# Attention block with two layer norms and a mixing layer: a slot's matrix work in six groups of one array shape, one exponential a unit, merged transfers

## The chip, the cores and the metric

The kernel runs on one core of one Trainium2 chip, in float32. The metric is the device time of one execution in microseconds, the median of several runs. TensorE multiplies matrices, ScalarE applies functions and copies out of PSUM, VectorE and GpSimd work elementwise, SyncE issues all the DMAs.

## The reference, cut to what matters

x has the shape (8, 512, 128). The batch is a loop of eight, one after the other.

```python
def _L0_attn_ref(tokens, norm_w, Wq, Wkv, Wout, q_gamma, k_gamma):      # QH, H, DH = 16, 8, 64
    x = _rmsnorm(tokens, norm_w)
    q = (x @ Wq) ...; k, v = (x @ Wkv) ...                                # heads
    q = _mh_rmsnorm(q, q_gamma); k = _mh_rmsnorm(k, k_gamma)              # l2norm over 64, scaled
    sim = jnp.einsum('bhgid,bhjd->bhgij', q, k)                           # g = 2 queries a key head
    sim = jnp.tanh(sim / 50.0) * 50.0
    sim = jnp.where(causal, neg, sim * DH ** (-0.5))
    attn = jax.nn.softmax(sim, axis=-1)
    return jnp.einsum('bhgij,bhjd->bhid', attn, v)... @ Wout              # summed over g

x = L0_attn_tokens
x = x + _layernorm(_L0_attn_ref(_layernorm(x), ...))
x = x + _layernorm(_L0_ffn_ref(_layernorm(x), ...))      # FFT, one sparse matrix, inverse FFT, bias
```

The second part is linear, so the kernel makes one 128x128 matrix `mix` of it at the start. The last einsum drops the group index, so the two query groups of a key head are added.

## The kernel before

**Tiling.** A batch is 512 tokens. Eight key heads make four pairs, a pair has two units (g = 0, 1), a unit is two heads with the same g on the two halves of the 128 partitions. Scores are computed with keys on the partitions, as causal strips: a unit is cut into parts u = 0, 1, 2 of 512, 384 and 256+128 columns for each of the two heads. ScalarE takes tanh from PSUM (`tanh`, L656) into `prob`, the exponential runs in place on SBUF (`exp`, L663, in two parts of 1792 and 768 columns), GpSimd zeroes the diagonal blocks (`mask`, L780, four instructions a unit), VectorE adds the key blocks into `p_sum` (`sums`, L944 to L949).

**A slot.** The body runs over b = 0..7 and, in it, over the pairs i = 0..3. Slot i of batch b computes the scores of pair i and, beside them, finishes pair i-1, weighs pair i-2, prepares pair i of batch b+1 (its projections into `raw`) and does a piece of the epilogue of batches b-1 and b-2. The stages `prep` (b <= 6), `post` (b >= 1), `late` (b >= 2) and `ahead` (b <= 5) say which of these exist. Each engine has its program written out by hand in the order in which it runs; they meet at semaphores only.

**TensorE in a slot** (L515 to L565): scores of two parts, `values` of the even unit of pair i-1, two parts, `project` (three 128x512 products), `denominators` of pair i-1, two parts, `values` of the odd unit, and what the slot has besides: values' projections and mixing (slot 0), sums of squares and output projection (slot 1), values' projections (slot 2), sums of squares, x1 transpose and token transpose (slot 3). The array shapes differ: scores have 64 rows a head (two heads side by side), values 64 columns a head, denominators and squares 32 columns (four side by side), projections and transposes use the whole array.

**Denominators.** `denominators` (L418) gives sums over the keys in a PSUM bank; VectorE's `invert` (L955) takes the reciprocal into `rden`; SyncE stores it to `den_rows` in DRAM and reads it back broadcast over 64 partitions into `spread` (`spread_den`, L242, four transfers of 128 KB); VectorE's `weigh` (L966) multiplies `acc` by it, which also frees `acc` for the values of the next pair. The inverse norms of queries and keys go the same way: squares by ScalarE (L621), `sum_squares`, `inverse_norms` on VectorE (16 small steps a batch half, L905 to L919), `store_norms` (four transfers), `spread_norms` (six transfers for a pair), `normalize`.

**Banks.** Everything but scores and `acc` shares two PSUM banks in turn, by the list `bank_sequence` (L47). A use waits (`vacant`) until the use two places before it has been copied out (`copied`). In slot 3 the list reads den, ssq, x1T, xT: the token transpose (L323) waits for the copy of ssq, which is the first step of `inverse_norms` (L905) at the beginning of the next slot on VectorE.

**Lines.** Names in the rows: `bank<-xT,w_c` L336 is `project`, `bank<-w_c,xT` L344 the values' projection, `bank<-sq,mark` L356 the sums of squares, `score<-raw` L379 scores, `acc<-prob,vs` L397 values, L418 denominators, `bank<-w_out,late` L428 the output projection, L436 x1 transpose, L443 mixing, `raw<-bank` L611, `vs<-bank` L627, `og<-acc,spread` L974 the weighing. A float32 product appears as two records, so "x6" is three products.

## Time and profile before

| what | value |
|---|---|
| median of 3 runs | 655.64 us (654.46 to 656.15) |
| the profiled execution | 656.39 us, of it the span 654.4 us |
| TensorE matmul busy | 570.9 us (87%) |
| ScalarE busy | 444.0 us (68%) |
| VectorE busy | 428.9 us (66%) |
| GpSimd busy | 219.1 us (33%) |
| mean granted TensorE clock | 0.952 of full speed |
| batch 3 (257.74 to 332.56 us) | 74.82 us |

The span runs from the first to the last instruction on the core; some 2 us of the execution lie outside it. Times in rows are from the span's start. Busy shares are means over start, eight batches and end. The granted clock is given as a share of 2.4 GHz; the lower level is 0.5.

### The profile page before, as it was taken

How to read it: one execution, taken by the hardware profiler on the slowest of the kernel's cores; microseconds unless marked ns; L12 is line 12 of the kernel's file. 1: busy time of each engine (PE TensorE's matmuls, PEld its weight loads, DVE VectorE, ACT ScalarE, POOL GpSimd, SP SyncE). 2: the span in 40 equal slices, each digit the busy share in tenths (PEclk: the TensorE clock that was granted, in tenths of full speed). 3: DMA queues.
4: the chain of work that ended last, by engine and by line, in shares of the span. 5: the costliest groups of instructions: out<-in, count | busy, mean ns of one | idle time of the engine just before them, and what ended most of it. 6: DMA issues, size and time to landing. Idle time of an engine off the chain costs nothing.

```text
span 654.4 us, 12294 instructions
## 1 busy us (share of the span) xinstructions
PE 570.9 (87%) x4591; PEld 308.3 (47%) x4591; DVE 428.9 (66%) x1002; ACT 444.0 (68%) x516; POOL 219.1 (33%) x381
## 2 busy tenths in 40 slices
PE   6789887999699986999879987999869998688794
PEld 4345433464344633464435634456434644345363
DVE  2365745776766876578756776568755686756756
ACT  3678765868578674868758775786848686565630
POOL 2215212244323541254413532234412243223413
PEclk9899988999989997999989999899979998899898
DMA  4123122313222142412332142122423122231111
GB/s 149 39 93 117 58 84 80 121 37 124 64 72 85 50 135 70 118 53 68 105 97 86 39 141 62 55 85 62 122 53 122 50 71 84 70 114 38 53 53 33
DMA packets 46004, 52.58 MB, mean 80 GB/s; under 512 B 7025, under 2 KB 25338, under 8 KB 45946
## 3 DMA queue, kind: packets, MB, share of 16 engines
q1 hardware_dynamic: 45946, 51.81, 26.1%
q8 instruction: 36, 0.59, 0.4%
q14 instruction: 22, 0.18, 0.1%
HBM read 47.26 MB, written 4.52 MB: 79 GB/s over the span
## 4 chain that ended last, share of the span: by engine, by line
PE 37%; DMA 20%; DVE 18%; SPq 10%; ACT 6%; issue 5%; POOL 3%; DVEq 0%; POOLq 0%; ACTq 0%
DMA spread<-den_rows 12%; PE score L379 11%; PE acc L397 9%; PE bank L336 6%; DMA den_rows<-rden 6%; SPq L276 4%; SPq L254 4%; ACT prob L663 3%; POOL prob L780 2%; ACT prob L656 2%; DVE og L974 2%; PE bank L418 2%; DVE raw L931 2%; DVE rden L955 2%; PE bank L344 2%
## 5 line engine op out<-in xcount | busy, mean ns | idle before, releaser
L780 POOL TENSOR_SCALAR_AFFINE_SELECT prob<-prob 128x256 f32<-128x256 f32 x256 | 138.5, 574 | 361.1 <-ACT prob L663 361.0
L656 ACT ACTIVATE prob<-score 128x768 f32<-128x768 f32 (+1 forms) x192 | 161.4, 880 | 61.8 <-PE score L379 59.8
L379 PE MATMUL score<-raw 64*128 64x512 f32 (+3 forms) x1024 | 175.1, 473 | 2.2 <-ACT prob L656 1.3
L397 PE MATMUL acc<-prob,vs 128*64 128x512 f32 (+3 forms) x1024 | 158.4, 453 | 19.4 <-DVE og L974 19.4
L663 ACT ACTIVATE prob<-prob 128x1792 f32<-128x1792 f32 (+1 forms) x128 | 155.5, 1268 | 0.0
L397 PEld LDWEIGHTS acc<-prob,vs 128*64 128x64 f32 x1024 | 69.8, 141 | 116.5 <-issue 76.2
L379 PEld LDWEIGHTS score<-raw 64*128 64x128 f32 x1024 | 90.1, 196 | 54.9 <-issue 40.4
L944 DVE TENSOR_TENSOR p_sum<-prob 128x768 f32<-128x768 f32 x64 | 69.2, 1081 | 63.1 <-POOL prob L780 62.8
L974 DVE TENSOR_TENSOR og<-acc,spread 128x512 f32<-128x512 f32 x64 | 43.7, 688 | 87.9 <-DMA spread<-den_rows 86.7
L336 PE MATMUL bank<-xT,w_c 128*128 128x512 f32 x192 | 95.2, 626 | 1.8 <-ACT raw L611 1.8
L611 ACT COPY raw<-bank 128x512 f32<-128x512 f32 x96 | 56.0, 586 | 26.1 <-PE bank L336 25.6
L336 PEld LDWEIGHTS bank<-xT,w_c 128*128 128x128 f32 x192 | 31.1, 189 | 62.8 <-issue 37.0
L947 DVE TENSOR_TENSOR p_sum<-p_sum,prob 128x512 f32<-128x512 f32 x64 | 44.6, 697 | 18.9 <-POOL prob L780 18.5
L621 ACT ACTIVATE sq<-raw 128x1536 f32<-128x1536 f32 x32 | 47.3, 1478 | 0.3
L931 DVE SCALAR_TENSOR_TENSOR raw<-raw,gain,scale 128x512 f32<-128x512 f32 x64 | 45.5, 752 | 0.0
L955 DVE RECIPROCAL rden<-bank 128x128 f32<-128x128 f32 x32 | 30.5, 952 | 11.4 <-PE bank L418 11.1
L753 POOL TENSOR_TENSOR ln<-ln,minus_half 128x4 f32<-128x4 f32 x29 | 36.3, 1251 | 2.4
L323 PE MATMUL bank<-ident,xin 128*128 128x128 f32 x32 | 7.1, 360 | 29.5 <-DVE ssg L905 29.5
L344 PE MATMUL bank<-w_c,xT 128*128 128x512 f32 x64 | 31.7, 618 | 0.9 <-ACT vs L627 0.9
L602 ACT COPY xT<-bank 128x512 f32<-128x512 f32 x8 | 4.7, 585 | 40.5 <-PE bank L323 40.5
L751 POOL TENSOR_SCALAR ln<-ln 128x4 f32<-128x4 f32 x29 | 9.9, 342 | 59.7 <-DVE ln L883 58.6
L949 DVE TENSOR_TENSOR p_sum<-p_sum,prob 128x256 f32<-128x256 f32 x64 | 27.3, 426 | 2.2
(113 smaller groups left out, 499.1 us busy)
## 6 DMA issues: line engine op xcount, KB each, us to landing
scale<-rn_rows SPq DMA_DIRECT2D x192, 128.0 KB, 2.9
spread<-den_rows SPq DMA_DIRECT2D x124, 128.0 KB, 3.2
xin<-in_L_attn_tokens_dram SPq DMA_DIRECT2D x8, 256.0 KB, 2.8
xres<-in_L_attn_tokens_dram SPq DMA_DIRECT2D x8, 256.0 KB, 3.9
den_rows<-rden SPq DMA_DIRECT2D x31, 64.0 KB, 1.6
out_dram<-res SPq DMA_DIRECT2D x7, 256.0 KB, 3.1
rn_rows<-rn SPq DMA_DIRECT2D x64, 6.0 KB
prob<-in_L_attn_Wkv_dram SPq DMA_DIRECT2D x2, 256.0 KB, 3.4
```

Of the source, the lines that this page charges most:

```text
L336: pe.matmul(bank_of(*use)[:], w_c[:, (3 * i + k) * P:(3 * i + k + 1) * P], xT[:], start=True, stop=True).then_inc(written(*use)[0], 1)
L344: pe.matmul(bank_of("v", m, t)[:], xT[:, t * P:(t + 1) * P], w_c[:, QK:], start=True, stop=True)\
L379: mm = pe.matmul(s[:, h, at:at + N - j * P], kq[rows, 0, j * P:(j + 1) * P], kq[rows, 1 + g, j * P:N], start=True, stop=True)
L397: mm = pe.matmul(acc[h * DH:(h + 1) * DH, g, j * P:N], vs[j][b % V_BUFS][:, head * DH:(head + 1) * DH], prob[q % P_BUFS][:, P_AT[j][h]:P_A ...
L611: act.copy(raw[n % RAW_BUFS][:, k, :], bank_of("pj", m, i, k)[:]).then_inc(copied("pj", m, i, k)[0], 1)
L621: act.activation(sq[i % 2][:], raw[n % RAW_BUFS][:], ACT.Square).then_inc(sq_done, 1)
L656: act.activation(prob[q % P_BUFS][:, at:at + 2 * w].rearrange("p (g n) -> p g n", g=2), score[(UNITS * k + u) % 2][:, :, 0:w], ACT.Tanh).t ...
L663: act.activation(prob[q % P_BUFS][:, part], prob[q % P_BUFS][:, part], ACT.Exp, scale=SOFTCLAMP * DH ** -0.5).then_inc(exp_done, 1)
L780: gp.affine_select(out=blk, in_=blk, compare_op=ALU.is_ge, fill=0.0, base=0, pattern=[[0, 2], [1, P]], channel_multiplier=-1).then_inc(mas ...
L931: ve.scalar_tensor_tensor(out=kq[:, 1 + g, :], in0=kq[:, 1 + g, :], scalar=gain[:, g * PAIRS + i:g * PAIRS + i + 1], in1=by[:, 1 + g, :], ...
L944: ve.tensor_tensor(s[:], first, second, ALU.add).then_inc(sum_done, 1)
L974: ve.tensor_tensor(og[g][:], acc[:, g, :], spread[g][:], ALU.mult).then_inc(og_done, 1)
```

## The change

It touches all five engines, since they share one order of work.

- **TensorE**: the slot becomes scores (two parts), whole-array work (projections and all that the slot has besides, new function `beside`), scores, both units' values, scores, denominators with the sums of squares. Work has moved between slots: x1 transpose to slot 0 a batch later, mixing and values' projections to slots 1 and 3, output projection to slot 2. In the last batch (no `prep`) the denominators stand ahead of the last scores and the values behind them.
- **ScalarE**: copies of the projections stand between the first tanh parts, the slot's other copies follow, and only then the exponential of the pair before's odd unit (before: ahead of all copies). One instruction over 2560 columns takes the place of two; the masks wait for all of it.
- **VectorE**: `invert` opens the slot and `weigh` of the same pair follows in it, with the slot's statistics or inverse norms between (before: `weigh` a slot later, ahead of everything). Pieces of the epilogue close slots 1 and 2 as before.
- **SyncE**: `spread` is one tensor, filled by two transfers of 256 KB; `scale` by two in place of six for a pair; `store_norms` is one of 64 KB in place of four of 6 KB. Storing and spreading the denominators of pairs 2 and 3 stand at the head of the next batch.
- Row order in `pick`, `mark`, `den_rows` and `rn_rows` follows from this and costs no instruction.

```diff
@@ bank_sequence: the order of bank uses in slot i of batch b
             if i == 0:
-                uses += [("den", b - 1, PAIRS - 1)] * (b >= 1) + [("v", nb, 0), ("v", nb, 1)] * prep
-                uses += [("mix", b)] * (b >= 1)
+                uses += [("x1T", b - 2)] * (b >= 2) + [("bias",)] * (b == 1) + [("den", b - 1, PAIRS - 1)] * (b >= 1)
             elif i == 1:
-                uses += [("den", b, 0)] + [("ssq", nb, 0)] * prep + [("op", b)] * (b >= 1)
+                uses += [("v", nb, 0), ("v", nb, 1)] * prep + [("mix", b - 2)] * (b >= 2)
+                uses += [("den", b, 0)] + [("ssq", nb, 0)] * prep
             elif i == 2:
-                uses += [("den", b, 1)] + [("v", nb, 2), ("v", nb, 3)] * prep
+                uses += [("op", b - 1)] * (b >= 1) + [("center",)] * (b == 0) + [("den", b, 1)]
             else:
-                uses += [("den", b, 2)] + [("ssq", nb, 1)] * prep + [("x1T", b)] + [("xT", b + 2)] * (b <= B - 3)
+                uses += [("v", nb, 2), ("v", nb, 3)] * prep + [("xT", b + 2)] * (b <= B - 3)
+                uses += [("den", b, 2)] + [("ssq", nb, 1)] * prep
...
@@ SyncE
-                for g in range(G):
-                    wait(sp, og_done, G * n + g - 1)
-                    for h in range(2):
-                        sp.dma_start(spread[g][h * DH:(h + 1) * DH, :],
-                                     den_of[g, h:h + 1, 0:N].broadcast_to([DH, N])).then_inc(spread_done[g], 16)
+                wait(sp, og_done, G * n)
+                for h in range(2):
+                    src = den_of[h:h + 1, :, 0:N].broadcast_to([DH, G, N])
+                    sp.dma_start(spread[h * DH:(h + 1) * DH, :, :], src).then_inc(spread_done, 16)
...
-                for t in range(T):
-                    sp.dma_start(rn_rows[:, t, :], rn[t * TILE_C:t * TILE_C + RN_ROWS, :]).then_inc(rn_stored, 16)
+                sp.dma_start(rn_rows.rearrange("r t n -> t r n"), rn[:]).then_inc(rn_stored, 16)
...
@@ TensorE, the slot
                     scores(b, i, 0, 0)
                     scores(b, i, 0, 1)
-                    if i >= 1:
-                        values(b, G * i - 2)
...
+                    beside(b, i, post, late, prep, ahead)
                     scores(b, i, 0, 2)
                     scores(b, i, 1, 0)
                     if prep:
-                        project(nb, i)
-                    if i >= 1:
+                        values_of_pair(b, i, post)
+                    elif i >= 1:
                         denominators(b, i - 1)
...
+                    if not prep:
+                        values_of_pair(b, i, post)
+                    elif i >= 1:
                         denominators(b, i - 1)
                     elif post:
                         denominators(p, PAIRS - 1)
...
+                    if prep and i % 2 == 1:
+                        sum_squares(nb, i // 2)
...
@@ ScalarE
-                for part in (slice(0, P_TOP), slice(P_TOP, P_LEN)):
-                    act.activation(prob[q % P_BUFS][:, part], prob[q % P_BUFS][:, part], ACT.Exp,
-                                   scale=SOFTCLAMP * DH ** -0.5).then_inc(exp_done, 1)
+                act.activation(prob[q % P_BUFS][:], prob[q % P_BUFS][:], ACT.Exp, scale=SOFTCLAMP * DH ** -0.5)\
+                   .then_inc(exp_done, 1)
...
@@ GpSimd, mask
-                    if part in (0, 2):
-                        wait(gp, exp_done, 2 * q + 1 + part // 2)
+                    if part == 0:
+                        wait(gp, exp_done, q + 1)
...
@@ VectorE, the slot
-                    if i >= 2:
-                        weigh(b, i - 2)
-                    elif post:
-                        weigh(p, i + 2)
+                    if prep or i == 0:
+                        if i >= 2:
+                            invert(b, i - 2)
+                        elif post:
+                            invert(p, i + 2)
...
+                    if prep:
+                        if i >= 2:
+                            weigh(b, i - 2)
+                        elif post:
+                            weigh(p, i + 2)
                     if i >= 1:
                         sums(b, G * i - 1)
```

The order of instructions shows it. **TensorE, batch 3**, the end of slot 1 before, from its three projections on (`raw` scores, `late` the output of attention):

```order
L336 MATMUL bank<-xT,w_c 128x512 x3
L418 MATMUL bank<-prob,pick 32x128 x4
L418 MATMUL bank<-p_sum,pick 32x128 x12
L379 MATMUL score<-raw 128x384 x2
L379 MATMUL score<-raw 128x256 x2
L379 MATMUL score<-raw 128x128 x2
L397 MATMUL acc<-prob,vs_0 64x512 x2
L397 MATMUL acc<-prob,vs_0 64x384 x2
L397 MATMUL acc<-prob,vs_0 64x256 x2
L397 MATMUL acc<-prob,vs_0 64x128 x2
L356 MATMUL bank<-sq,mark 32x128 x24
L428 MATMUL bank<-w_out,late 128x128 x16
```

and after, from the last scores of slot 1 into slot 2:

```order
L390 MATMUL score<-raw 128x384 x2
L390 MATMUL score<-raw 128x256 x2
L390 MATMUL score<-raw 128x128 x2
L429 MATMUL bank<-prob,pick 32x128 x4
L429 MATMUL bank<-p_sum,pick 32x128 x12
L367 MATMUL bank<-sq,mark 32x128 x24
L390 MATMUL score<-raw 128x512 x2
L390 MATMUL score<-raw 128x384 x2
L347 MATMUL bank<-xT,w_c 128x512 x3
L439 MATMUL bank<-w_out,late 128x128 x16
```

The denominators have moved to the end of the slot, directly ahead of the squares; the output projection has moved behind the next slot's first scores and projections.

**VectorE, batch 3, slot 1**, before (`og`, `late` are the weighing, `ln` the token statistics, `raw` the normalization, `rden` the reciprocal):

```order
L974 TENSOR_TENSOR og<-acc,spread 128x512 x2
L980 TENSOR_TENSOR late<-og 128x512
L880 BN_STATS ln_0<-xin 128x6 x4
L883 BN_AGGR ln_1<-ln_0 128x2 x4
L944 TENSOR_TENSOR p_sum<-prob 128x768
L947 TENSOR_TENSOR p_sum<-p_sum,prob 128x2x256
L949 TENSOR_TENSOR p_sum<-p_sum,prob 128x2x128
L929 TENSOR_TENSOR raw<-raw,scale 128x512
L931 SCALAR_TENSOR_TENSOR raw<-raw,gain,scale 128x512 x2
L955 RECIPROCAL rden<-bank 128x128
```

and after:

```order
L980 RECIPROCAL rden<-bank 128x128
L905 BN_STATS ln_0<-xin 128x6 x4
L908 BN_AGGR ln_1<-ln_0 128x2 x4
L999 TENSOR_TENSOR og<-acc,spread 128x512 x2
L1005 TENSOR_TENSOR late<-og 128x512
L969 TENSOR_TENSOR p_sum<-prob 128x768
L972 TENSOR_TENSOR p_sum<-p_sum,prob 128x2x256
L974 TENSOR_TENSOR p_sum<-p_sum,prob 128x2x128
L954 TENSOR_TENSOR raw<-raw,scale 128x512
L956 SCALAR_TENSOR_TENSOR raw<-raw,gain,scale 128x512 x2
```

The reciprocal has moved from the tenth place to the first, and the weighing behind it now waits for this same reciprocal's way through DRAM.

**ScalarE, batch 3, slot 1**, before (`prob<-score` tanh, `prob<-prob` exponential):

```order
L656 ACTIVATE prob<-score 128x1024
L656 ACTIVATE prob<-score 128x768
L663 ACTIVATE prob<-prob 128x1792
L663 ACTIVATE prob<-prob 128x768
L656 ACTIVATE prob<-score 128x768
L656 ACTIVATE prob<-score 128x1024
L611 COPY raw<-bank 128x512 x3
L663 ACTIVATE prob<-prob 128x1792
L663 ACTIVATE prob<-prob 128x768
L621 ACTIVATE sq<-raw 128x1536
L656 ACTIVATE prob<-score 128x768 x2
L632 COPY attn<-bank 128x512
```

and after:

```order
L680 ACTIVATE prob<-score 128x1024
L635 COPY raw<-bank 128x512 x2
L680 ACTIVATE prob<-score 128x768
L635 COPY raw<-bank 128x512
L651 COPY vs_0<-bank 128x512 x2
L661 COPY res<-bank 128x512
L686 ACTIVATE prob<-prob 128x2560
L645 ACTIVATE sq<-raw 128x1536
L680 ACTIVATE prob<-score 128x768
L680 ACTIVATE prob<-score 128x1024
L686 ACTIVATE prob<-prob 128x2560
```

The first exponential of the slot has moved behind the three projection copies and the slot's other copies.

## Rows read from the trace of the kernel before

**Rows 1.** The waits over the run: engine, line, waited for, us, times, longest.
```profile
PE bank L323 <- DVE ssg L905: 29.5, 6, 5.5
```
**Rows 2.** Stretches: batch 0, batches 1 to 6, batch 3, last batch and end.
```profile
35.95:106.64 70.69, 59.39 (x467) 30.07 (x467) 43.56 (x93) 50.53 (x59) 19.51 (x34) 0.98 0.26 84
106.64:558.26 451.62, 413.81 (x3351) 218.66 (x3350) 310.47 (x707) 330.72 (x383) 160.39 (x256) 0.95 0.28 83
257.74:332.56 74.82, 68.36 (x562) 36.16 (x561) 52.60 (x122) 55.12 (x64) 27.98 (x44) 0.98 0.30 86
558.26:654.40 96.14, 72.03 (x609) 45.22 (x608) 63.80 (x160) 45.61 (x51) 30.78 (x56) 0.92 0.19 58
```
**Rows 3.** TensorE's timeline, slot 3 of batch 3: start, us, what, idle before.
```profile
309.64 1.77 PE L379 MATMUL score<-raw 64*128 64x512 f32 x8
312.73 2.38 PE L397 MATMUL acc<-prob,vs 128*64 128x512 f32 x16 [1.31 <-DVE og L974]
315.03 1.78 PE L379 MATMUL score<-raw 64*128 64x256 f32 x12
316.75 2.98 PE L336 MATMUL bank<-xT,w_c 128*128 128x512 f32 x6
319.98 0.43 PE L418 MATMUL bank<-prob,pick 128*32 128x128 f32 x8 [0.25 <-DVE p_sum L949]
...
320.99 1.57 PE L379 MATMUL score<-raw 64*128 64x384 f32 x12
...
324.79 1.52 PE L356 MATMUL bank<-sq,mark 128*32 128x128 f32 x48
...
331.80 0.83 PE L323 MATMUL bank<-ident,xin 128*128 128x128 f32 x4 [4.91 <-DVE ssg L905]
332.56 3.22 PE L379 MATMUL score<-raw 64*128 64x512 f32 x8
```
**Rows 4.** ScalarE's timeline in the same slot.
```profile
310.88 1.73 ACT L656 ACTIVATE prob<-score 128x1024 f32<-128x1024 f32 x2 [0.49 <-PE score L379]
...
319.77 0.59 ACT L611 COPY raw<-bank 128x512 f32<-128x512 f32 x1 [0.41 <-PE bank L336]
320.25 2.43 ACT L663 ACTIVATE prob<-prob 128x1792 f32<-128x1792 f32 x2
322.58 1.47 ACT L621 ACTIVATE sq<-raw 128x1536 f32<-128x1536 f32 x1
```
**Rows 5.** Timelines of VectorE (slots 1 and 3, batch 3) and of GpSimd (last row).
```profile
289.88 1.17 DVE L1001 SCALAR_TENSOR_TENSOR res<-res,ln,bias_all 128x128 f32<-128x128 f32 x4
...
292.35 0.69 DVE L974 TENSOR_TENSOR og<-acc,spread 128x512 f32<-128x512 f32 x1
...
321.77 0.95 DVE L955 RECIPROCAL rden<-bank 128x128 f32<-128x128 f32 x1
...
325.06 0.42 DVE L949 TENSOR_TENSOR p_sum<-p_sum,prob 128x256 f32<-128x256 f32 x1
327.93 0.69 DVE L974 TENSOR_TENSOR og<-acc,spread 128x512 f32<-128x512 f32 x1 [2.45 <-DMA spread<-den_rows]
330.04 0.69 DVE L974 TENSOR_TENSOR og<-acc,spread 128x512 f32<-128x512 f32 x1 [1.41 <-DMA spread<-den_rows]
...
331.37 0.28 DVE L905 TENSOR_SCALAR ssg<-bank 128x128 f32<-128x128 f32 x1
...
335.08 0.29 DVE L919 SCALAR_TENSOR_TENSOR rn<-yxx,rn 128x128 f32<-128x128 f32 x1
...
322.02 2.21 POOL L780 TENSOR_SCALAR_AFFINE_SELECT prob<-prob 128x256 f32<-128x256 f32 x4 [1.69 <-ACT prob L663]
```
**Rows 6.** The DMA queue of SyncE in slot 3: issue start, time of issuing.
```profile
322.74 0.33 SPq L249 DMA_DIRECT2D den_rows<-rden  x1
324.31 2.37 SPq L254 DMA_DIRECT2D spread<-den_rows  x4
```
**Rows 7.** TensorE's timeline in the last batch, after a longer gap.
```profile
612.04 4.02 PE L397 MATMUL acc<-prob,vs 128*64 128x512 f32 x16 [2.39 <-DVE og L974]
```

More of the change, by code:

```diff
@@ L126, in build @@
         rden = sb("rden", [P, P])
-        spread = [sb(f"spread{i}", [P, N]) for i in range(G)]
+        spread = sb("spread", [P, G, N])
         og = [sb(f"og{i}", [P, N]) for i in range(G)]
@@ L174, in build @@
         mask_done = sem("mask_done"); sum_done = sem("sum_done"); av_done = sem("av_done")
-        rden_stored = sem("rden_stored"); spread_done = [sem(f"spread{g}_done") for g in range(G)]
+        rden_stored = sem("rden_stored"); spread_done = sem("spread_done")
         og_done = sem("og_done"); o_done = sem("o_done")
@@ L513, in last_mixing, with beside, values_of_pair @@
                 mm.then_inc(last_mix, 1)
+            def beside(b, i, post, late, prep, ahead):
+                p, nb = b - 1, b + 1
+                if prep:
+                    project(nb, i)
+                if i == 0:
+                    if late:
+                        x1_transpose(b - 2)
+                    elif post:
+                        setup_bias()
+                    else:
+                        setup_mix()
+                elif i == 1:
+                    if prep:
+                        project_values(nb, (0, 1))
+                    if late:
+                        mixing(b - 2)
+                elif i == 2:
+                    if post:
+                        out_project(p)
+                    else:
+                        setup_center()
+                else:
+                    if prep:
+                        project_values(nb, (2, 3))
+                    if ahead:
+                        token_transpose(b + 2)
+            def values_of_pair(b, i, post):
+                if i >= 1:
+                    values(b, G * i - 2)
+                    values(b, G * i - 1)
+                elif post:
+                    values(b - 1, UN - 2)
+                    values(b - 1, UN - 1)
+                else:
+                    setup_mix2()
             def iteration(b, par, post, late, prep, ahead):
@@ L581, in _ @@
             batches(iteration)
[L582 removed]
+            x1_transpose(B - 2)
+            mixing(B - 2)
             last_warm(LAST_WARM)
@@ L717, in _ @@
                 wait(act, og_done, UN * B - G)
-                act.copy(spread[g][:], score[1][:, g, :]).then_inc(last_spread, 1)
+                act.copy(spread[:, g, :], score[1][:, g, :]).then_inc(last_spread, 1)
             for half in range(2):
@@ L906, in inverse_norms @@
                 wait(ve, *copied(*use))
-                wait(ve, rn_stored, 64 * chain)
+                wait(ve, rn_stored, 16 * chain)
                 then(ve.tensor_scalar(ssh[:], ssg[:], -0.5, None, ALU.mult))
@@ L995, in x1_stats, with mix_out @@
                 stats(2, p, lambda t: x1[p % 2][:, t, :])
-            def mix_out(b, p):
+            def mix_out(p):
                 wait(ve, rs_done[2], p + 1)
-                wait(ve, *copied("mix", b))
+                wait(ve, *copied("mix", p))
                 for t in range(T):
```

267 lines of the change are left out of this document (127 added, 140 removed).

## The prediction

> **What bounds the kernel now.** I read the busy shares by stretch first, then TensorE's timeline of one batch, then the waits, then the other engines' timelines for the links between them. A batch has four slots, one for each pair of heads. The batch at 257.74 us takes 74.82 us and TensorE is busy in 68.36 of them [rows 2]; the reader is to see that TensorE is the bound wherever it doesn't wait. Its gaps sit in slot 3: 1.31 us for a free accumulator, and 4.91 us ahead of the token transpose, whose bank is the one that VectorE's first step of the inverse norms must empty [rows 3]. That wait comes in six batches, 29.5 us in all [rows 1], and each time the next score group runs at the lower clock level: 3.15 us to the next group in place of 1.70 [rows 3]. So a batch is 74.82 - 6.5 (the gaps) - 1.4 (the clock) = 66.9 us of pure work in order.
>
> **Lengths of TensorE's groups**, start to start or, the same, a group's duration less an overlap of 0.07: two score groups of 512+384 columns 1.70, of 384+512 1.72, of 768 columns 1.50, values of one unit 2.30, three projections 2.91, denominators 1.01, sums of squares 1.45 [rows 3]. 128 columns more cost 1.72-1.50 = 0.22 (0.215 in what follows). Taking the columns off leaves 0.15 for a values group (10 steps), 0.15 for denominators (4), 0.16 for squares (6), 0.2 for the score groups: what a boundary between groups costs. Before, a batch has 8+9+8+9 = 34 groups of one array shape, after it 24, so ten boundaries go: **2.3 us a batch** with projections near 0.33 (12 steps off 2.91), 1.5 if each were 0.15. Pure work after: every slot 1.70+2.91+1.72+(2.30+2.15)+1.50+1.01 = 13.3; slot 0 adds the x1 transpose 0.56 (0.76 to the next group [rows 3], less a boundary), slot 1 two value projections 1.72, mixing 0.86 and squares 1.29, slot 2 the output projection 3.44, slot 3 projections 1.72, transpose 0.56, squares 1.29. That gives 13.9, 17.2, 16.7, 16.9 = 64.7.
>
> **The token transpose** now asks for the bank of a values copy, which ScalarE makes within the group: its wait and the low clock behind it go. What is late next is the question; four links answer it. I count in us from a slot's start (its first scores).
>
> Link 1, ScalarE. The first tanh starts at 1.24 (310.88 against 309.64); the third projected chunk can be copied 3.02 after the projections begin [rows 3, 4], which is at 1.70. The second tanh now stands between copies two and three, so copy three runs 4.9 to 5.4 and whatever extras there are follow: the x1 copy in slot 0 (its exponential of the odd unit starts at 5.95), two v copies and the y copy in slot 1 (8.0), none in slot 2 (5.4), v, v, xT in slot 3 (7.65). Before, this exponential stood ahead of all copies. It takes 2.33 in two parts [rows 4]; as one I take 2.25 (between 2.13 and 2.33: at most one start-up goes).
>
> Link 2, GpSimd. Four masks take 2.2 [rows 5] and now start only when the whole exponential is done, not at its first part. So the second values group can start 2.25+0.1+2.3 = 4.65 after the exponential: 10.6, 12.7, 10.1, 12.3. TensorE would reach it at 9.15, 11.2, 12.0, 10.9. **New waits of 1.45, 1.5, 0 and 1.4.**
>
> Link 3, VectorE. The denominators are now inverted and weighed in one slot, the DMA round between them. Today: reciprocal 321.77 to 322.72, store issued at 322.74, spread issued 1.57 later, first two transfers usable 3.62 after that, all four 5.73 [rows 5, 6]. After: two transfers of twice the bytes. All in place not before 3.62 and not after 5.73; I take 4.2, nearer the first, as only two issues are left. Round: 0.02+1.57+4.2 = 5.8; the first weighing adds 0.7. Beside it lie 4.0 us of inverse norms in slots 0 and 2 (331.37 to 335.37 [rows 5]), 1.3 of token statistics in slot 1, some 3 of residual work in slot 3: hidden, as they are shorter than 5.8.
> The Trainium skill, DMA: Bandwidth & Descriptors, Anatomy of one DMA, has a transfer at about 2.0 us plus bytes over 436 GB/s, for another issue path. By it the second transfer would be in place at 0.6+2.6 = 3.2 and the time some 3 us lower. The trace is above the rule: its first two need 3.62, of which the rule explains 0.6+2.3.
>
> Link 4, the bank. The projections of slots 0 and 2 wait for the reciprocal of the slot before (those of slots 1 and 3 with their second chunk). VectorE reaches it after the sums of the even unit, which end 5.8 after that unit's exponential starts (2.25, 0.1, and 3.46 from first mask to last sum: 322.02 to 325.48 [rows 5]). That exponential follows the odd one by its 2.25, squares 1.37 and two tanh 1.6, both less an overlap of 0.1 [rows 4]: 5.2 (slot 2: 5.7 with the attention copy). Behind the sums come mix and statistics of y in slot 1, 2.47 (289.88 to 292.35 [rows 5]), and a like piece, 2.3, in slot 2.
>
> Put together, with S for the next slot's start: **slot 0** ends at 10.6+2.2+1.5+1.0 = 15.3; sums end at 5.95+5.2+5.8 = 17.0, S+1.7. **Slot 1**: reciprocal until S+2.7, chunk two waits 0.15; end 12.7+0.15+2.2+1.5+2.3 = 18.9; VectorE free at 8.0+0.15+5.2+5.8+2.5, so S+2.8. **Slot 2**: reciprocal until 3.8, the first chunk, wanted at 1.70, waits 2.1; weighing begins at 3.8+5.8, in time for TensorE at 9.8+2.1; end 18.8; VectorE free at 5.4+2.1+5.7+5.8+2.3, S+2.5. **Slot 3**: reciprocal until 3.5, chunk two, wanted at 2.7, waits 0.8; first weighing done at 3.5+5.8+0.7 = 10.0 against 9.4; masks until 13.1; end 19.1; sums end S+0.3, so slot 0 waits for no bank, and its weighing (1.3+5.8+0.7 = 7.8, against 6.9) costs 0.9 that the masks would cost anyway. Sum 72.1, of it 7.4 waits: **2.7 less than 74.8**. The large gain of the transpose is mostly handed back.
>
> **Whole run**, against the profiled 656.4 (span 654.4; median of the runs 655.64). Batches 1 to 6 take 451.6, 75.3 each [rows 2]. After: batch 1 70.4 (no mixing yet), four of 72.1, batch 6 71.7 (no token transpose): 430.5, so -21.1. Batch 0, 70.7 now: with no denominators at first and no epilogue its slots come to 11.6+17.9+15.1+18.3 = 62.9, so -7.8. Last batch and end, 96.1 [rows 2]: it has values at each slot's end, so the DMA round spans two slots as now; slots are 16.4, 16, 16 against 49.6 for three; the denominators ahead of the last values let the reciprocal run beside these: 2.0; -3.2. Sum 656.4-32.1 = 624.3. The batches 1 to 6 average more than the 74.82 from which my links come, although the last has no token wait: without it the other five stand some 1.4 higher. Such scatter I have not counted; I add 1.0 for each of seven, and take off 0.8 for the median: **631**.
>
> Nothing for the rest: scale transfers 192 to 64 and norm stores 64 to 16 leave SyncE's queue sooner, but SyncE waits there anyway; a norm store now moves 64 KB, wanted a slot later. Fewer issues ahead of a den store: 0 to 0.5 us a slot, inside the range.
>
> **Rivals.**
> (a) VectorE isn't late: the sums of the even unit end 2 us sooner than I think, or banks come free at once. The bank waits cost 0.15+2.1+0.8 a batch; without them 631-21 = 610. For: VectorE has idle time (52.6 busy of 74.8 [rows 2]). Against: its chain is made of waits for GpSimd.
> (b) The round is long: transfers twice as large are usable at 5.73. Slot 0 +1.0, slot 1 +0.1, slot 3 +0.6: 1.7 a batch, 631+12 = 643. Alike if boundaries are worth nothing, which would be the change not doing what it says: 2.3 a batch, 647. Both: 659. For: the bytes are the same 512 KB.
> (c) Slower, by the clock. Instead of one gap of 5 us a batch there are four or five of 0.2 to 2.2. Behind a gap of 2.39 a values group took 4.02 in place of 2.37 [rows 7]; behind 1.31 it took 2.38 [rows 3]. If new gaps are as long as that one, each costs 1.65. It decides from 15 of the 28 slots on (25/1.65); with all, 631+46 = 677. Against: my gaps are shorter than 2.39, and those ahead of the second values group stand right behind dense work.
>
> **How the numbers follow.** Forecast case (619 to 643) 0.52; (a) 0.15 (600 to 618); (b) 0.20 (643 to 657, of it 0.02 within 0.3% of 655.6); (c) 0.13 (above 655, of it 0.01 within). A difference under 0.3% can't be told from none. Range 608 to 655: it leaves out (c) and the lower third of (a). Faster 0.86, same 0.03, slower 0.11.
>
> **What would show it.** Right: the token transpose without idle time; TensorE waiting ahead of the second values group for GpSimd (1 to 2 us in slots 0, 1, 3); about 2 us ahead of slot 2's first projection for the reciprocal; values group pairs of 4.45; spread usable near 4.2 after issue; 64 exponentials of 2.3. Wrong: og waiting over 7 us after the reciprocal (b); no wait at the projections (a); score or values groups at twice their length in most slots (c). The forecast falls if a batch takes under 69 or over 75 us.

## The result: 2.8% slower, and the profile after

The changed kernel takes 674.54 us (median of 4 runs, 670.85 to 677.61) against 655.89 before, a ratio of 1.0278 (95% interval 1.0211 to 1.0344). The forecast was 631. The profiled execution took 670.85 us, with a span of 668.9.

The same stretches as in [rows 2] (from, to, length, then busy time and instructions of PE, PEld, DVE, ACT and POOL, granted clock, DMA share, GB/s), changed kernel:

```profile
36.29:106.40 70.11, 61.69 (x466) 31.15 (x466) 40.13 (x85) 50.17 (x53) 21.07 (x34) 0.93 0.34 78
106.40:568.13 461.73, 405.93 (x3350) 218.91 (x3346) 310.07 (x715) 321.43 (x334) 160.15 (x256) 0.97 0.33 82
260.86:338.77 77.91, 67.52 (x564) 36.81 (x560) 51.85 (x123) 53.81 (x56) 28.55 (x44) 0.98 0.32 84
568.13:668.90 100.77, 75.03 (x616) 48.47 (x612) 63.32 (x161) 44.70 (x42) 29.32 (x56) 0.87 0.23 57
```

Batch 0 keeps its length (70.1 for 70.7), batches 1 to 6 are 10.1 us longer in all, the last batch and the end 4.6. TensorE's largest waits over the run, which answer to [rows 1]:

```profile
PE acc L408 <- DVE og L999: 45.9, 20, 3.6
PE bank L429 <- DVE p_sum L974: 15.8, 4, 5.0
PE bank L347 <- DVE rden L980: 11.1, 8, 1.8
...
PE acc L408 <- POOL prob L805: 4.2, 4, 1.2
```

The 29.5 us of the token transpose are gone. In their place stand 45.9 us in which a values group waits for its accumulator, which the weighing (`og`) must read first; before, that wait came to 19.4 us. TensorE's timeline in slot 3 of batch 3 (as [rows 3]):

```profile
317.03 1.77 PE L390 MATMUL score<-raw 64*128 64x512 f32 x8
...
321.04 1.98 PE L347 MATMUL bank<-xT,w_c 128*128 128x512 f32 x4 [1.19 <-DVE rden L980]
...
325.00 0.60 PE L334 MATMUL bank<-ident,xin 128*128 128x128 f32 x4
325.52 1.78 PE L390 MATMUL score<-raw 64*128 64x256 f32 x12
330.50 4.53 PE L408 MATMUL acc<-prob,vs 128*64 128x512 f32 x32 [3.19 <-DVE og L999]
```

The token transpose runs without idle time, and one group of scores later TensorE stands still for 3.19 us. VectorE's rows of that slot (as [rows 5]) say for what:

```profile
320.03 0.95 DVE L980 RECIPROCAL rden<-bank 128x128 f32<-128x128 f32 x1
...
322.88 0.38 DVE L908 BATCH_NORM_AGGREGATE ln<-ln 128x2 f32<-128x6 f32 x4
329.75 1.29 DVE L999 TENSOR_TENSOR og<-acc,spread 128x512 f32<-128x512 f32 x2 [6.49 <-DMA spread<-den_rows]
```

And SyncE's queue (as [rows 6]; issue start, time of issuing), with slot 2's spread first and then slot 3:

```profile
303.40 1.25 SPq L259 DMA_DIRECT2D spread<-den_rows  x2
305.70 0.56 SPq L268 DMA_DIRECT2D rn_rows<-rn  x1
308.87 1.12 SPq L278 DMA_DIRECT2D scale<-rn_rows  x2
321.01 0.32 SPq L249 DMA_DIRECT2D den_rows<-rden  x1
322.57 1.25 SPq L259 DMA_DIRECT2D spread<-den_rows  x2
323.91 1.20 SPq L278 DMA_DIRECT2D scale<-rn_rows  x2
325.16 0.58 SPq L241 DMA_DIRECT2D out_dram<-res  x1
325.78 0.51 SPq L237 DMA_DIRECT2D xres<-in_L_attn_tokens_dram  x1
```

From issue to first weighing it is 329.75-322.57 = 7.18 us, and both weighings come in one piece (x2). In slot 2, where only a small store follows, the first weighing starts at 308.79, 5.39 us after the issue. Over batches 1 to 6 slots 0 and 2 show 5.3 to 5.8 us, slots 1 (the scales' 768 KB issued right behind) 6.4 to 6.7, slots 3 (the scales, the output store and two loads behind) 6.9 to 7.2. The profile's list of issues agrees (KB each, median us from issue to landing of a single transfer).

```profile
scale<-rn_rows SPq DMA_DIRECT2D x64, 384.0 KB, 5.6
spread<-den_rows SPq DMA_DIRECT2D x62, 256.0 KB, 4.5
```

Before, a spread transfer of 128 KB took 3.2 us and a scale transfer of 128 KB 2.9.

### The profile page after: what moved, and what is told of

Same layout as the page of the kernel before. It is cut to its first block and busy times, and to the rows that moved or that the text cites. A ratio compares the mean times of both kernels' runs of the same rounds, so it can differ in the third digit from the quotient of the medians.

```text
span 668.9 us, 12017 instructions
## 1 busy us (share of the span) xinstructions
PE 568.6 (85%) x4591; PEld 313.2 (47%) x4591; DVE 424.6 (63%) x1002; ACT 433.4 (65%) x452; POOL 219.0 (33%) x381
## 5 line engine op out<-in xcount | busy, mean ns | idle before, releaser
L805 POOL TENSOR_SCALAR_AFFINE_SELECT prob<-prob 128x256 f32<-128x256 f32 x256 | 145.7, 604 | 388.1 <-ACT prob L686 388.1
L408 PE MATMUL acc<-prob,vs 128*64 128x512 f32 (+3 forms) x1024 | 161.7, 471 | 50.1 <-DVE og L999 45.9
L390 PE MATMUL score<-raw 64*128 64x512 f32 (+3 forms) x1024 | 168.0, 457 | 3.5 <-ACT prob L680 2.6
L686 ACT ACTIVATE prob<-prob 128x2560 f32<-128x2560 f32 x64 | 150.9, 2357 | 0.0
L408 PEld LDWEIGHTS acc<-prob,vs 128*64 128x64 f32 x1024 | 74.6, 147 | 151.9 <-issue 74.9
L956 DVE SCALAR_TENSOR_TENSOR raw<-raw,gain,scale 128x512 f32<-128x512 f32 x64 | 49.7, 817 | 0.0
L778 POOL TENSOR_TENSOR ln<-ln,minus_half 128x4 f32<-128x4 f32 x29 | 31.8, 1098 | 2.4
L429 PE MATMUL bank<-p_sum,pick 128*32 128x128 f32 x768 | 28.8, 286 | 0.0
L429 PE MATMUL bank<-prob,pick 128*32 128x128 f32 x256 | 14.3, 298 | 15.8 <-DVE p_sum L974 15.8
L954 DVE TENSOR_TENSOR raw<-raw,scale 128x512 f32<-128x512 f32 x32 | 21.9, 685 | 8.8 <-DMA scale<-rn_rows 8.8
```

What stands on the lines that cost most here:

```text
L390: mm = pe.matmul(s[:, h, at:at + N - j * P], kq[rows, 0, j * P:(j + 1) * P], kq[rows, 1 + g, j * P:N], start=True, stop=True)
L408: mm = pe.matmul(acc[h * DH:(h + 1) * DH, g, j * P:N], vs[j][b % V_BUFS][:, head * DH:(head + 1) * DH], prob[q % P_BUFS][:, P_AT[j][h]:P_A ...
L429: mm = pe.matmul(bank_of(*use)[rows, 0:P], pick[:, t, :], src, start=(t == 0), stop=(t == T - 1))
L686: act.activation(prob[q % P_BUFS][:], prob[q % P_BUFS][:], ACT.Exp, scale=SOFTCLAMP * DH ** -0.5)\
L805: gp.affine_select(out=blk, in_=blk, compare_op=ALU.is_ge, fill=0.0, base=0, pattern=[[0, 2], [1, P]], channel_multiplier=-1).then_inc(mas ...
L956: ve.scalar_tensor_tensor(out=kq[:, 1 + g, :], in0=kq[:, 1 + g, :], scalar=gain[:, g * PAIRS + i:g * PAIRS + i + 1], in1=by[:, 1 + g, :], ...
```

## The experiments

The theory: the merged spread is what costs, since the first unit's weights now arrive with the last byte of all. Rivals: the new order itself; the merged transfers of the inverse norms; the low clock; the single exponential. All ratios below are against the kernel before.

### Taking the merging back, all of it and the spread alone

All transfers as before (against the changed kernel):

```diff
-                sp.dma_start(rn_rows.rearrange("r t n -> t r n"), rn[:]).then_inc(rn_stored, 16)
+                for t in range(T):
+                    sp.dma_start(rn_rows[:, t, :], rn[t * TILE_C:t * TILE_C + RN_ROWS, :]).then_inc(rn_stored, 16)
...
-                wait(sp, og_done, G * n)
-                for h in range(2):
-                    src = den_of[h:h + 1, :, 0:N].broadcast_to([DH, G, N])
-                    sp.dma_start(spread[h * DH:(h + 1) * DH, :, :], src).then_inc(spread_done, 16)
+                for g in range(G):
+                    wait(sp, og_done, G * n + g - 1)
+                    for h in range(2):
+                        sp.dma_start(spread[h * DH:(h + 1) * DH, g, :],
+                                     den_of[h:h + 1, g, 0:N].broadcast_to([DH, N])).then_inc(spread_done[g], 16)
```

(and six scale transfers a pair for two).

> The changed kernel with all its transfers as they were (spread in four of 128 KB with a semaphore a group, scale in six, norm stores in four); the order of work on every engine stays the changed one. Theory 1, the merged transfers make the round from reciprocal to weighing long (og starts 5.4 to 7.2 us after the spread is issued, where the first pair of small ones was usable after 3.6): the first weighing starts 1.8 to 3 us sooner in the slots that wait, 25 waits of some 1.5 us go, 640 to 655 us. Theory 2, the placing is what costs (reciprocal and weighing in one slot), whatever the transfers: the wait only moves from the first to the second group, 668 to 680 us.

Measured: 646.41 us, ratio 0.9854 (0.983 to 0.9879).

The last part of the diff alone, the norms' transfers left merged:

> The changed kernel with only the spread back in four transfers of 128 KB; scale (two of 384 KB a pair) and norm stores stay merged. Theory 1 in its narrow form (the size of the spread's own transfers counts): nearly all of the gain of the kernel with all old transfers, 645 to 658 us. Its wide form (big scale, token and residual transfers queued right behind share the engines with the spread): less than half of it, 660 to 672 us, og still late in slots 1 and 3. Theory 2: 668 to 680 us.

Measured: 645.34 us (643.18 to 648.21), ratio 0.9852 (0.9811 to 0.9893). Both runs lie in the range of the first theory. So the spread's cut explains 29 us of the changed kernel's time and the norms' merging nothing that shows. Its stretches, and then the waits that matter here:

```profile
36.65:100.71 64.06, 57.52 (x466) 29.81 (x467) 40.13 (x85) 50.15 (x53) 21.04 (x34) 1.00 0.35 85
100.71:541.77 441.06, 395.73 (x3351) 216.82 (x3347) 311.35 (x714) 321.21 (x334) 168.47 (x256) 1.00 0.34 86
541.77:642.30 100.53, 74.81 (x616) 48.31 (x612) 63.91 (x162) 44.67 (x42) 29.24 (x56) 0.87 0.21 57
```

```profile
PE acc L410 <- POOL prob L807: 29.7, 19, 1.9
PE bank L349 <- DVE rden L982: 15.9, 13, 1.8
...
PE acc L410 <- DVE og L1001: 3.6, 9, 1.1
```

In slot 3 of its batch 3 the spread is issued at 305.45; VectorE and TensorE:

```profile
302.90 0.95 DVE L982 RECIPROCAL rden<-bank 128x128 f32<-128x128 f32 x1
...
309.35 0.69 DVE L1001 TENSOR_TENSOR og<-acc,spread 128x512 f32<-128x512 f32 x1 [3.21 <-DMA spread<-den_rows]
311.02 0.69 DVE L1001 TENSOR_TENSOR og<-acc,spread 128x512 f32<-128x512 f32 x1 [0.98 <-DMA spread<-den_rows]
```

```profile
310.11 2.38 PE L410 MATMUL acc<-prob,vs 128*64 128x512 f32 x16
314.30 2.37 PE L410 MATMUL acc<-prob,vs 128*64 128x512 f32 x16 [1.81 <-POOL prob L807]
```

The first unit's weights are used 3.90 us after the issue, in time for TensorE, and the second's at 5.57; over the run it is 3.5 to 4.1, and 5.0 to 5.8 in nearly all slots. All 512 KB are thus in place about as late as in the merged form with nothing behind it (5.3 to 5.8): what the merging loses is the early half. The wait that is left is the one for the masks. The saving shows twice: TensorE is busy 554.6 us here and 568.6 in the changed kernel, for the same instructions, and idle 87.7 against 100.3. Of the 26.6 us between the two spans 14.0 are thus lower clock behind the gaps and 12.6 are idle time.

### The transfers behind the spread

```diff
                 wait(sp, norm_done, 3 * (n - 1))
+                if dens >= 0:
+                    wait(sp, spread_done, 32 * (dens + 1))
```

> The changed kernel with one wait added on SyncE's queue: the two reads of the inverse norms that follow the merged spread at once in slots 1 and 3 (768 KB) are issued only when the spread has landed. In the changed kernel a spread with nothing behind it was used 5.4 us after its issue and one with these reads behind it 6.4 to 7.2 us. Theory (the transfers issued behind take bandwidth from it): in slots 1 and 3 the first weighing starts 5.0 to 5.6 us after the issue, TensorE's waits for it fall from 45.9 us to 20 to 35, and the time to 650 to 664. Rival (the merged transfer is slow by itself, or what the scales lose by being late costs as much as it gains): 668 to 680.

Measured: 654.27 us (652.74 to 657.22), ratio 0.9976 (0.9945 to 1.0008). The first weighing now comes 5.2 to 5.8 us after the issue in nearly every slot (one of 6.06), and TensorE's wait for it falls to 31.0 us in 18 times. That is what the first theory expected. So of the 29 us some 20 come from the transfers queued behind the spread in slots 1 and 3, and some 9 from the first unit having to wait for the second's bytes (654.3 to 645.3). With four small transfers the same 768 KB follow too, in slot 3 of batch 3 issued at 307.91, 2.46 us after the spread (1.34 in the changed kernel), and there the second unit's weights are still used at 5.57 (5.0 to 5.8 in slots 1 and 3 of batches 1 to 6). So large transfers behind the spread are seen to cost time in the merged form only; whether that is because they follow sooner or because the spread's own pieces are larger wasn't separated.

### Two transfers, cut by unit

```diff
-                wait(sp, og_done, G * n)
-                for h in range(2):
-                    src = den_of[h:h + 1, :, 0:N].broadcast_to([DH, G, N])
-                    sp.dma_start(spread[h * DH:(h + 1) * DH, :, :], src).then_inc(spread_done, 16)
+                for g in range(G):
+                    wait(sp, og_done, G * n + g - 1)
+                    src = den_of[:, g, 0:N].rearrange("h (o n) -> h o n", o=1).broadcast_to([2, DH, N])
+                    sp.dma_start(spread[:, g, :], src).then_inc(spread_done[g], 16)
```

> The changed kernel with its merged spread cut the other way: still two transfers of 256 KB a slot, but one for each unit (all 128 partitions of spread[:, g]) with a semaphore of its own, the first unit's issued first; the inverse norms keep their merged stores and reads. Cut by half of the head pair, both transfers must land before the first weighing can start. Theory (what costs is that the first unit's weights come with the last byte of both, not the number or size of the transfers): the first weighing starts 3.7 to 4.5 us after the issue, 1 to 2.5 us before it does in the changed kernel, and the time is that of the four small transfers, 643 to 650 us, ratio 0.98 to 0.99. Rival (a transfer of 256 KB takes long by its own size, whatever it carries: 4.5 us in the changed kernel against 3.2 us for 128 KB): the first weighing starts 4.5 to 5.5 us after the issue and the time stays between 655 and 672.

Measured: 821.32 us, ratio 1.252 (1.2484 to 1.2556). Both theories missed. In one slot the issue is at 314.20, the weighings at 321.25 and 326.42, 7.05 and 12.2 us later, and until then SyncE issues beside them only one store of 64 KB, at 316.71. That stretch (columns as in the result's first table):

```profile
315.50:321.00 5.50, 3.87 (x20) 1.67 (x18) 1.08 (x4) 5.28 (x7) 0.18 (x1) 1.00 0.15 57
321.00:326.30 5.30, 3.81 (x16) 1.42 (x16) 0.69 (x1) 4.97 (x4) 1.57 (x5) 0.68 0.13 49
```

The DMA share is 0.13 to 0.15 of sixteen engines, two of sixteen, and 256 KB take 5.2 us: 49 to 57 GB/s, where the spread of the changed kernel ran at 164 to 199 GB/s (305.0 to 308.0, in pieces of half a microsecond). The source's first dimension is here the 2 halves; in all other forms it is the 64 partitions of a half. The Trainium skill, DMA: Bandwidth & Descriptors, Why a DMA increments its semaphore by 16 and not by 1, says that a transfer runs on the largest number of engines, up to 16, that divides the slowest dimension of both sides. By that rule this form gets two engines and the trace agrees (0.13 is 2/16). So this run doesn't tell whether an early half in 256 KB would do as well as in two of 128 KB; a form with the 64 rows first for both halves wasn't tried.

### The transfers in the kernel before

The same merging on the kernel before, all of it, then the spread alone, then the norms alone (the diffs are the change's own, with `store_den` and `spread_den` in one function as before):

> The kernel before with spread, scale and norm stores merged as in the change and nothing moved. Theory 1: the first weighing comes 1.5 to 3 us later in each slot, but values of the even unit stand one slot further from the reciprocal here, so only slot 3 and slot 0 grow: 660 to 675 us. Theory 2: transfers are not it, 650 to 658 us.

Measured: 705.74 us (705.29 to 707.78), ratio 1.0771 (1.0745 to 1.0797), far above what either theory gave.

> The kernel before with one part of the transfers' merging alone: the denominators' reciprocals are spread in two transfers of 256 KB a slot on one semaphore; inverse norms as before. All merged transfers together made the kernel before 50 us slower (705.7). Theory (the spread is the part that counts, as it was in the changed kernel, where giving back the four small ones took 29 us off and the norms' transfers nothing): 695 to 708 us. Rival (in the kernel before the merged norms count as well, since its token transposes wait behind the squares and these behind the exponentials, 31.5 us of waits there on the copy of the squares): 675 to 690, with the next run 15 to 30 us above the kernel before.

Measured: 696.7 us (691.26 to 696.89), ratio 1.0588 (1.0535 to 1.064).

> The kernel before with the other part alone: one store of the inverse norms for four, and two reads of 384 KB a pair for six of 128 KB; the denominators' spread as before. Theory: within 5 us of the kernel before (650 to 660), since the normalised rows are wanted long after they land. Rival (the merged reads, queued ahead of the reciprocals' store, hold the next round up, or the inverse norms' own chain is late): 670 to 685.

Measured: 655.04 us, ratio 0.9988 (0.9956 to 1.0019).

TensorE's waits in the first of these:

```profile
PE acc L393 <- DVE og L970: 58.9, 17, 5.2
PE bank L319 <- DVE ssg L901: 31.5, 6, 6.0
```

The spread is again the part that counts, 41 us here against 29 in the new order. Why the old order suffers more no experiment shows, but the waits suggest it. In the old order the wait for the accumulator grows from 19.4 us to 46.6 with the spread alone (58.9 with all), and little gets shorter for it: idle time grows from 83.5 to 107.1 us. In the new order it grows from 3.6 to 45.9, but the waits for the masks fall from 29.7 to 4.2, and idle time grows only from 87.7 to 100.3. The norms' transfers alone cost nothing, and another 9 us (696.7 to 705.7) when they stand behind a merged spread, which fits the run above: for pair 3 the first weighing then comes 6.6 to 7.0 us after the issue, against 5.4 to 6.1 with the spread alone.

### The order alone: squares behind the token transpose

In the kernel before, the transposes of slot 3 go ahead of the sums of squares, in TensorE's order and in the list of banks:

```diff
-                        if prep:
-                            sum_squares(nb, 1)
                         if post:
                             x1_transpose(b, p)
                         else:
                             setup_center()
                         if ahead:
                             token_transpose(b + 2)
+                        if prep:
+                            sum_squares(nb, 1)
```

> The kernel before with one exchange in slot 3: the sums of squares stand behind the x1 and token transposes, on TensorE and in the bank list, so that the token transpose asks for the bank of the denominators in place of that of the squares. If the wait of 29.5 us and the low clock behind it (six times 1.4 us) can be had without the rest of the change, 655.9 less up to 38, less what og makes of it (values now reached sooner): 618 to 635 us. If the next wait (weighing of the pair before, at 328.6 and 330.7 us in the trace of before) takes its place fully: 645 to 655 us.

Measured: 640.6 us (637.46 to 646.64), ratio 0.9783 (0.9722 to 0.9844), between the two expectations. The 29.5 us wait is gone; the waits for `og` rise from 19.4 to 28.5 us and those for the sums from 13.1 to 23.5, so 19.5 of it are handed back there, while TensorE's busy time falls from 570.9 to 560.2 us as the low clock behind the old wait goes. This small swap is worth about as much as the changed kernel's whole reordering with the small transfers (645.3; the two intervals overlap).

The run also prices what the grouping by array shape is worth. It has the 34 groups of one array shape of the kernel before, the changed order 24, and both have batches in which the granted clock is 1.00 throughout. One of each, this run first, then the changed kernel with four small transfers:

```profile
323.26:394.91 71.65, 66.75 (x564) 35.67 (x561) 52.58 (x122) 55.13 (x64) 28.02 (x44) 1.00 0.29 90
246.84:320.42 73.58, 66.14 (x565) 36.47 (x561) 52.14 (x123) 53.77 (x56) 29.33 (x44) 1.00 0.34 89
```

TensorE's busy time is 66.75 against 66.14 us: ten boundaries fewer save some 0.6 us a batch, and 5.6 us over the run (560.2 to 554.6, mean granted clock 0.977 in both).

### The exponential in one piece or two

On the changed kernel:

```diff
-                act.activation(prob[q % P_BUFS][:], prob[q % P_BUFS][:], ACT.Exp, scale=SOFTCLAMP * DH ** -0.5)\
-                   .then_inc(exp_done, 1)
+                for part in (slice(0, P_TOP), slice(P_TOP, P_LEN)):
+                    act.activation(prob[q % P_BUFS][:, part], prob[q % P_BUFS][:, part], ACT.Exp,
+                                   scale=SOFTCLAMP * DH ** -0.5).then_inc(exp_done, 1)
...
-                    if part == 0:
-                        wait(gp, exp_done, q + 1)
+                    if part in (0, 2):
+                        wait(gp, exp_done, 2 * q + 1 + part // 2)
```

> The changed kernel, merged transfers and all, with the exponentials in two parts again and masks that wait for one part each. Behind the four small transfers this took 15 us off (645.3 to 630.2). Theory (masks and weights of a slot are wanted by the same values groups; where the weights come last, masks that are early gain nothing, so the two prices don't add up): 664 to 672, 2 to 10 below the changed kernel. Rival (the prices are independent): 657 to 661.

Measured: 656.44 us (653.98 to 666.38), ratio 0.9999 (0.9964 to 1.0035). With the four small spread transfers besides:

> The changed kernel with the four small spread transfers, and besides each unit's exponential in two parts again, its masks waiting for one part each, as in the kernel before. With the four small transfers the largest wait left on TensorE was that of the second values group for the masks, 29.7 us in 19 waits. Theory (the single exponential behind the copies is what makes these masks late, by the 1.1 us that its first part would have been done earlier): 18 to 25 us of these waits go, 622 to 632 us. Rival (the waits move on: the second part's masks, the banks for the reciprocal, and 0.25 us more work on ScalarE in each of 64 units): 638 to 648, no better than the 645.3 of the four small transfers alone.

Measured: 630.2 us (628.93 to 630.26), ratio 0.9597 (0.9572 to 0.9623). Its waits:

```profile
PE bank L349 <- DVE rden L983: 18.1, 17, 2.8
PE bank L431 <- DVE p_sum L977: 13.1, 4, 4.2
PE acc L410 <- POOL prob L808: 11.2, 13, 1.2
```

The masks' wait falls from 29.7 to 11.2 us and the time by 15. With the late spread the same edit takes off 12.6 us by the spans (668.9 to 656.3) and 18 by the medians: the two prices add up, and the expectation that masks gain nothing where weights come last fell. Of the 12.6 us, 3.8 are shorter waits for `og` (45.9 to 42.1), 2.9 for the masks (4.2 to 1.3), 2.5 for the sums ahead of the denominators (15.8 to 13.3) and 3.3 less busy time for the same matmuls. The single exponential on the kernel before (the same diff the other way round):

> The kernel before with one exponential a unit of 2.35 us in place of two of 1.09 and 1.4 us, masks behind the whole; order and transfers as before. In the kernel before TensorE hardly waits for masks (the values group of a unit stands a third of a slot behind its exponential). Theory (a single exponential costs where its masks are wanted next, and is otherwise 0.15 us less work on ScalarE each): within 5 us of the kernel before, 648 to 660. Rival (the masks, 1.0 us later in each of 64 units, are late before too): 665 to 680.

Measured: 664.11 us (662.35 to 669.08), ratio 1.0138 (1.009 to 1.0186). It costs 8.5 us even in the old order, between the two expectations. One pass of 2.36 us (mean) leaves ScalarE 3.5 us less busy over the run (440.5 for 444.0), and GpSimd, whose first masks could start after the first part, waits for the whole.

Last, with small transfers and two parts, the odd unit's exponential of slots 1 and 3 moved ahead of the value copies:

```diff
                     if prep:
                         p_copy(nb, i, (2,))
+                    if i % 2:
+                        exp(b, G * i - 1)
```

> The four small spread transfers, exponentials in two parts, and the odd unit's exponential in slots 1 and 3 moved ahead of the value copies and the epilogue's or token's copy. Theory of the prediction's link 1 (what stands ahead of the exponential on ScalarE makes masks late in slots 1 and 3 by up to 3.4 us; 11 us of mask waits are left): 5 to 9 us below the 630.2 without this step, 621 to 625. Rival (the value copies are then 2.5 us later and so is the bank that the denominators want, so the reciprocal's round is later): 630 to 640.

Measured: 627.55 us (626.94 to 631.49), ratio 0.9547 (0.9497 to 0.9597). Between the two ranges that were expected, and its interval overlaps that of the run without the step (0.9572 to 0.9623), so nothing is shown for it. New waits of 10.6 and 8.8 us for the value copies' banks take the place of those for masks and for the reciprocal. Both versions beat both kernels, by some 4% against the kernel before.

The parts of the change, then: the order, with small spread transfers and exponentials in two parts, takes 25.6 us off (655.8 to 630.2), the single exponential gives back 15 (645.3), the merged spread 29 (674.5).

## Why the prediction was wrong

It said 631 (608 to 655), 0.86 for faster; it is 674.5 and slower. Of its rivals (c) gave slower, by another path; that its 677 lies near the measured time is luck.

**Link 3 failed: "All in place not before 3.62 and not after 5.73; I take 4.2".** It is 5.3 to 5.8 where nothing large follows and 6.4 to 7.2 in slots 1 and 3. From the reciprocal's end to the weighing it is 6.9 us or more in every slot of batches 1 to 6 and over 8 in slots 1 and 3; over 7 was the sign that the prediction named for its rival (b). Batch 3 takes 77.9 us, over the 75 at which it said that the forecast falls. Two things went wrong in it. The value inside the bounds was chosen by the number of issues; but the upper end was the time at which all 512 KB had landed before, and that was the nearer row for a semaphore that waits for all of them. And the upper end was no bound. The scales' 768 KB follow within 1.3 us of the spread's issue and are themselves issued in 1.2 (323.91 against 322.57); before they followed after 2.4 us and their six issues took 3.7. The prediction had put fewer issues at "Nothing for the rest". The first error costs 9 us, the second 20. Rival (b) priced the first at 1.7 us a batch, 12 in all, against 9 measured: right in mechanism, and given 0.20 (its 12 count from 4.2 for all the bytes, the 9 from small transfers whose first half is usable at 3.5 to 4.1); the second had no rival.

**The rest of the batch comes near once the transfers are small.** Batch 3, slots 0 to 3, in us: forecast 15.3, 18.9, 18.8, 19.1 = 72.1; four small transfers 16.0, 19.0, 18.7, 19.9 = 73.6; the changed kernel 18.0, 19.4, 18.7, 21.7 = 77.9. The changed kernel's misses are in slots 0 and 3, where the forecast let the weighing be hidden by the masks.

**The boundaries failed too: "2.3 us a batch".** With small transfers TensorE is busy 66.14 us in batch 3 and stands still 7.44. The forecast had 64.7 of work and 7.4 of waits, so the whole miss of that batch is work. Ten boundaries were priced by what is left of a group's length when its columns are taken off; measured, they save 0.6 us, also less than the 1.5 that the prediction gave for small ones. Where whole-array groups now follow each other, little is saved: three projections with another whole-array group behind them take 2.82 start to start (262.56 to 265.38 in the changed kernel), for 2.91 before. The 1.0 us a batch that was added for scatter made up for most of this, which was luck.

The other steps:

- The token transpose: as forecast, no idle time before it, and its low clock gone.
- Links 1 and 2 (masks late by 1.45, 1.5, 0, 1.4): with small transfers 1.64, 1.25, none, 1.81 in batch 3, and 29.7 us over the run. In the changed kernel mostly covered by the longer wait for `og`. One exponential takes 2.36 for 2.25.
- Link 4 (0.15, 2.1, 0.8): 1.77 and 1.19 in slots 2 and 3 of the changed kernel, none in slot 1.
- Values pairs 4.53 for 4.45, as forecast. Batch 0: 70.1 for 62.9, with small transfers 64.1, so the term was sized 1.2 too low.
- Batches 1 to 6: 461.7 for 436.5 (scatter counted in); 441.1 with small transfers.

**The last batch was another miss: -3.2 forecast, +4.6 measured, in both versions (100.8 and 100.5).** "Slots are 16.4, 16, 16" came to 18.3, 17.7 and 15.8, and the end, which was to be 2.0 shorter, is 2.4 longer (48.9 for 46.5). The denominators now stand ahead of both values groups and wait for the sums, with nothing left before them. Changed kernel, last batch:

```profile
577.39 0.66 PE L429 MATMUL bank<-prob,pick 128*32 128x128 f32 x8 [5.02 <-DVE p_sum L974]
577.82 1.51 PE L429 MATMUL bank<-p_sum,pick 128*32 128x128 f32 x24
579.25 2.83 PE L390 MATMUL score<-raw 64*128 64x384 f32 x12
...
595.77 0.65 PE L429 MATMUL bank<-prob,pick 128*32 128x128 f32 x8 [4.73 <-DVE p_sum L974]
...
628.75 0.66 PE L429 MATMUL bank<-prob,pick 128*32 128x128 f32 x8 [4.56 <-DVE p_sum L974]
```

The kernel before had this wait too (in its last batch 5.55, 2.14, 2.34 and 1.20 us), but a values group of 2.3 us stood ahead of it. In the changed kernel the scores behind it run at the low clock in three of the four slots (2.83, 2.18 and 2.75 us in place of 1.57), in the kernel before in one (2.94).

**Rival (c), the clock, was half right.** Lower clock is 14.0 of the 26.6 us that the merged spread adds to the span. But the price isn't tied to the gap's length. Three pairs of values groups behind such waits:

```profile
366.02 6.22 PE L408 MATMUL acc<-prob,vs 128*64 128x512 f32 x32 [2.13 <-DVE og L999]
442.52 5.89 PE L408 MATMUL acc<-prob,vs 128*64 128x512 f32 x32 [3.02 <-DVE og L999]
519.37 6.22 PE L408 MATMUL acc<-prob,vs 128*64 128x512 f32 x32 [1.95 <-DVE og L999]
```

and the one shown above ran in 4.53 after 3.19. Eight of the 20 waits were followed by a slow pair (1.4 to 2.9 us more), the others not. In the first 2 us of the pairs at 270.23, 366.02 and 519.37 the mean granted clock is 0.73, 0.68 and 0.75, in those of the pair at 330.50 it is 1.00.

The sum, then: 631 forecast, +14 for what was mis-sized besides the spread (about 8 of it in the last batch, 5 in batches 1 to 6, where the boundaries' miss is larger but the added scatter covers part of it; 645.3 measured with small transfers), +9 for the early half lost, +20 for the transfers queued behind: 674.

## What to carry to other kernels

Before merging transfers, ask which consumer starts on the first piece: a merged transfer has one landing time, that of its last byte, and here what was issued right behind it moved that further out. Merge those whose data are wanted late (the norms' transfers here, free in time as long as the spread was small) and keep small and first the ones on a round trip that an accumulator waits for; if something large must follow, hold it until they have landed. Keep an instruction in two parts when a consumer can start on the first: the single exponential cost 8.5 us in the old order and 15 in the new. When a step moves ahead of its filler, price the wait that the filler hid. Before reordering a whole kernel for its array shapes, look for the one wait that costs most: here one exchange in slot 3 gave 15 us, and ten boundaries fewer some 0.6 us a batch.

## What the runs showed of the hardware beyond what was expected

- A read whose first dimension is 2 used two sixteenths of the DMA (share 0.13, 49 GB/s; 256 KB in 5.2 us), and cost 147 us over the changed kernel.
- Transfers issued later on the same queue can delay an earlier one: 768 KB issued 1.3 us after a merged spread moved its use from 5.3-5.8 to 6.4-6.7 us, and a store and two loads more to 6.9-7.2. Issued 2.5 us after the first of four small transfers they didn't: the last of these was used at 5.0 to 5.8 us.
- TensorE's clock after idle time: of waits of 1.9 to 3.6 us some were followed by groups at 6.22 us (granted clock 0.68 to 0.75 in their first 2 us) and some by groups at 4.53 (1.00), with no order by length.
- Fewer changes of array shape saved little: ten fewer, 0.6 us of 66.75 at a granted clock of 1.00.
